# Attention and gated FFN on eight cores: the value bias moves behind attention, clears move to GpSimd, and batch 1's preparation moves ahead of the loop

### Which function is being tuned?

```python
def attn(x):                                   # D = 128, 16 heads of 8, 512 tokens
    qkv = x @ qkv_w.T + qkv_b
    q, k, v = split_into_heads(qkv)
    q, k = rope(q), rope(k)
    scores = einsum('bhid,bhjd->bhij', q, k) * 8 ** -0.5
    attn = softmax(where(causal, -inf, scores))
    out = einsum('bhij,bhjd->bhid', attn, v)   # then heads side by side
    return out @ proj_w.T + proj_b

def ffn(x):                                    # ternary weights times a scale, hidden 512
    h = silu(lin(x, w1)) * lin(x, w2)
    h = gelu(lin(h, h1)); h = gelu(lin(h, h2))
    return lin(h, w3)

x = x + layernorm(attn(layernorm(x)))
x = x + layernorm(ffn(layernorm(x)))
```

### What was edited?

The value bias is no longer added to V by GpSimd; it is added per partition as the turned attention outputs leave PSUM (the rows of a softmax sum to one). The query and key bias comes by DMA on all partitions instead of by a multiply. GpSimd clears batch 1's V and the last key slot instead of ScalarE. Batch 1's statistics, centring, turn and first QKV multiply come ahead of the loop, and its other steps earlier. PE's first multiplies are 14 of zeros instead of 6 of ones. Batch 1's x and the FFN weights are loaded without a wait for batch 0's x, behind it in the queue. ScalarE writes both copies of a high part of batch 1 in one instruction.

```diff
-LOW_SUMS = (13, 20, 42, 47, 53, 58, 64, 69)
+LOW_SUMS = (11, 12, 20, 47, 53, 58, 64, 69)
-XN1_STEP, QKV1_STEPS = 6, (7, 8, 9, 10)
-HIGH0_STEPS = {2: 4, 3: 10}
-CLEAR_STEP = 11
-ROPE_STEPS = (14, 15, 21, 25)
-K_STEPS, Q_STEPS = (24, 26, 29, 32), (33, 34, 35, 37)
+QKV1_STEPS = (6, 7, 9)
+HIGH0_STEPS = {2: 4, 3: 8}
+ROPE_STEPS = (14, 15, 18, 23)
+SPLITS1 = {19: (0, 0), 22: (0, 1), 25: (1, 0), 27: (1, 1), 29: (1, 2), 31: (1, 3), 34: (0, 2), 36: (0, 3)}
-    at = {-1: ["bias", "xn0", "xm0"] + [f"qkv0{t}" for t in range(TILES)] + ["q0", "k0", "copy0"]}
+    at = {-1: ["xn0", "xm0"] + [f"qkv0{t}" for t in range(TILES)] + ["xn1", "q0", "k0", "copy0", "qkv10"]}
-WARM_FIRST = 6
-WARM = {"q0": 20}
-WARM_LAST = 8
+WARM_FIRST = 14
+WARM = {"q0": 16}
 # sync queue
             sp.dma_start(x_sb[:, 0, 0:half], x_in[0][:, 0:half]).then_inc(x_in_sem[0], 16)
-            sp.dma_start(bias_row, qkv_b).then_inc(bias_in, 16)
-            sp.wait_ge(x_in_sem[0], 16 * 2)
             sp.dma_start(x_sb[:, 1], x_in[1]).then_inc(x_in_sem[1], 16)
...
 # GpSimd, ahead of the loop
+            inverse_root("in1")
+            for name in ("xn0", "xm0"):
+                pool.wait_ge(f_full[f_bank(name)], f_uses(name))
+            nc.gpsimd.tensor_tensor(xn[:], x_sb[:, 1], meanvar[:, :, 0:1].to_broadcast([P, TILES, D]),
+                                    ALU.subtract).then_inc(ln_done, 1)
+            nc.gpsimd.memset(v_sb[:, 1], 0.0).then_inc(v_cleared, 1)
...
+            nc.gpsimd.memset(alone_all[:, (KRING - 1) * PER * TOKENS:].bitcast(F32), 0.0).then_inc(last_cleared, 1)
-            for t in range(TILES):
-                v_bias(t)
 # TensorE
-            pe.wait_ge(ones_made, 1)
+            pe.wait_ge(blank_made, 1)
             for _ in range(WARM_FIRST):
-                nc.tensor.matmul(bank_o[:, 0:P], all_ones[:], all_ones[:], start=True, stop=True)
+                nc.tensor.matmul(bank_o[:, 0:P], blank, blank, start=True, stop=True)
-            keep_warm(WARM_LAST)
 # ScalarE
-            act.dma_start(ropes[:].rearrange("p t c -> p (t c)"), rope).then_inc(consts_in, 16)
+            for dst, src in ((ropes[:].rearrange("p t c -> p (t c)"), rope), (qkvb[:], qk_b)):
+                act.dma_start(dst, src).then_inc(consts_in, 16)
-            clear_v(slice(0, half))
-            nc.scalar.activation(qkvb[:], banks[:, F_BANKS[f_bank("bias")], 0:3 * D],
-                                 ACT.Copy).then_inc(f_empty[f_bank("bias")], 1)
                 if n == 0:
-                    clear_v(slice(half, TILES))
+                    leave("xn1")
+                    leave_v0(1)
+                    leave_v0(2)
-            for t in range(TILES - 1, 0, -1):
-                leave_v0(t)
+            leave_v0(TILES - 1)
+            leave("qkv10")
-                if s == CLEAR_STEP:
-                    clear_keys(2)
+                    nc.scalar.activation(oT[:], banks[:, F_BANKS[b]], ACT.Identity, bias=v_bias[:]).then_inc(f_empty[b], 1)
 # VectorE
+            dve.wait_ge(x_in_sem[1], 16)
+            row_stats(x_sb[:, 1], range(TILES))
             dve.wait_ge(ln_rstd, NORMS.index("in0") + 1)
+            norm_moments(NORMS.index("in1"))
+            dve.wait_ge(consts_in, 16 * 2)
...
-            dve.wait_ge(x_in_sem[1], 16)
-            row_stats(x_sb[:, 1], range(1))
             leave_first_k()
-            row_stats(x_sb[:, 1], range(1, TILES))
-            norm_moments(NORMS.index("in1"))
```

More of the change, by code:

```diff
@@ L62 @@
 EARLY_BANKS = {"qkv00": BANK_E, "qkv01": BANK_E + 1, "qkv02": BANK_E + 2, "q0": BANK_S, "k0": BANK_S + 1,
-               "copy0": BANK_E, "xm0": BANK_S, "bias": BANK_S + 1, "xn1": BANK_E, "qkv10": BANK_E + 1, "qkv11": BANK_E + 2, "qkv12": BANK_E,
+               "copy0": BANK_E, "xm0": BANK_S, "xn1": BANK_S + 2, "qkv10": BANK_E + 1, "qkv11": BANK_E + 2, "qkv12": BANK_E,
                "qkv13": BANK_E + 1}
@@ L78 @@
 HIGH_STEPS = (33, 40, 51, 62)
-LOW_SUMS = (13, 20, 42, 47, 53, 58, 64, 69)
+LOW_SUMS = (11, 12, 20, 47, 53, 58, 64, 69)
 FIRST_HIGHS, FIRST_LOWS = 4, 4
 HIGHS0, ROPES0 = FIRST_HIGHS + 2 * (GROUPS - 1), GROUPS - 1
-XN1_STEP, QKV1_STEPS = 6, (7, 8, 9, 10)
-HIGH0_STEPS = {2: 4, 3: 10}
-CLEAR_STEP = 11
-ROPE_STEPS = (14, 15, 21, 25)
-K_STEPS, Q_STEPS = (24, 26, 29, 32), (33, 34, 35, 37)
+QKV1_STEPS = (6, 7, 9)
+HIGH0_STEPS = {2: 4, 3: 8}
+ROPE_STEPS = (14, 15, 18, 23)
+SPLITS1 = {19: (0, 0), 22: (0, 1), 25: (1, 0), 27: (1, 1), 29: (1, 2), 31: (1, 3), 34: (0, 2), 36: (0, 3)}
+SPLIT_ORDER = list(SPLITS1.values())
+KEYS_SPLIT = 1 + max(n for n, (i, _) in enumerate(SPLIT_ORDER) if i)
+LOW_BEHIND = 1
 GATE_BANKS = ((BANK_F, BANK_S + 2), (BANK_S, BANK_S + 1))
@@ L127, in side_work @@
             put(STEPS * u - 10, f"k{u}")
-    put(XN1_STEP, "xn1")
-    for t in range(TILES):
-        put(QKV1_STEPS[t], f"qkv1{t}")
+    for t in range(1, TILES):
+        put(QKV1_STEPS[t - 1], f"qkv1{t}")
     for step, name in ((ON0_STEP, "on0"), (PROJ0_STEP, "proj0"), (FLAG_STEP, "flag"), (XT0_STEP, "xt0")):
@@ L158, in f_uses, with build @@
     return sum(f_bank(other) == f_bank(name) for other in before) + more
-def build(nc, x_in, qkv_w, proj_w, qkv_b, proj_b, ffn_w, ffn_s, rope, out):
+def build(nc, x_in, qkv_w, proj_w, qk_b, v_b, proj_b, ffn_w, ffn_s, rope, out):
     ctx = ExitStack()
@@ L175, in build @@
         wproj = sb("wproj", [P, D])
-        qkvb = sb("qkvb", [P, 3 * D])
+        qkvb = sb("qkvb", [P, 2 * D])
         projb = sb("projb", [P, D])
@@ L212, in build @@
         oT_rows = sb("oT_rows", [P, TOKENS])
+        blank = oT_rows[:, 0:P]
         rden = sb("rden", [P, TILES, PAIR * PER])
@@ L226, in build @@
         scales = sb("scales", [P, 4 * KT + 1])
+        v_bias = sb("v_bias", [P, 1])
         half12 = sb("half12", [P, 2 * KT])
@@ L230, in build @@
         qk = (qk0[:], work[:, 8 * TOKENS:].rearrange("p (t a d) -> p t a d", t=TILES, a=2))
-        bias_row = work[0:1, 6 * TOKENS:6 * TOKENS + 3 * D]
         any_lo = sb("any_lo", [P, 2 * W_PIECES])
@@ L254, in build @@
         wqkv_in = sem("wqkv_in")
-        bias_in = sem("bias_in")
         consts_in = sem("consts_in")
         ones_made = sem("ones_made")
+        blank_made = sem("blank_made")
         x_centred = sem("x_centred")
         qk_left = sem("qk_left")
-        v_biased = sem("v_biased")
         lo_rest = sem("lo_rest")
@@ L266, in build @@
         alone_cleared = sem("alone_cleared")
+        last_cleared = sem("last_cleared")
         w_in = [sem(f"w_in{n}") for n in range(W_PIECES)]
@@ L360, in _ @@
                 sp.dma_start(ffn_f32[:, piece], ffn_w[:, piece]).then_inc(w_in[n], 16)
-            for dst, src in ((wproj, proj_w), (projb, proj_b)):
+            for dst, src in ((wproj, proj_w), (projb, proj_b), (v_bias, v_b)):
                 sp.dma_start(dst[:], src).then_inc(proj_in, 16)
@@ L368, in _ @@
                 if u < KRING:
-                    sp.wait_ge(alone_cleared, u)
+                    sp.wait_ge((alone_cleared, last_cleared)[u - 1], 1)
                 sp.wait_ge(f_empty[f_bank(name)], f_uses(name))
@@ L429, in rope_tile @@
                 pool.wait_ge(rope_pool, 4 * n)
-                v = v_sb[:, 1, t, :, 0:PER * ROWS].rearrange("p g (j r) -> p g j r", r=ROWS)[:, :, :, 0:HD]
-                nc.gpsimd.tensor_tensor(v, v, qkvb[:, 2 * D:3 * D].rearrange("p (g j d) -> p g j d", g=GROUPS, j=PER),
+                nc.gpsimd.tensor_tensor(qk[1][:, t], qk[1][:, t], qkvb[:].rearrange("p (a d) -> p a d", a=2),
                                         ALU.add).then_inc(bias_added, 1)
-                nc.gpsimd.tensor_tensor(qk[1][:, t], qk[1][:, t], qkvb[:, 0:2 * D].rearrange("p (a d) -> p a d", a=2),
-                                        ALU.add).then_inc(bias_added, 1)
-                pool.wait_ge(bias_added, 2 * (t + 1))
+                pool.wait_ge(bias_added, t + 1)
                 source, dst, part = (by_head(x) for x in (qk[1][:, t], rot[:, t], turned[:, 0]))
@@ L476, in low_rest @@
                                         ALU.subtract).then_inc(lo_rest, 1)
[L478 to L486, removed]
+            inverse_root("in1")
[4 more added lines that the diff above has]
+            nc.gpsimd.memset(v_sb[:, 1], 0.0).then_inc(v_cleared, 1)
+            pool.wait_ge(v_cleared, 1)
+            nc.gpsimd.memset(ones_col[:, 1], 1.0).then_inc(consts_made, 1)
+            pool.wait_ge(consts_in, 16 * 2)
             pool.wait_ge(rope_dve, 8)
@@ L491, in _ @@
             low_rest(0, 1)
[L493 to L498, removed]
             rope_group(3)
@@ L531, in _ @@
                 if s == PROJ0_STEP:
-                    pool.wait_ge(proj_in, 16 * 2)
+                    pool.wait_ge(proj_in, 16 * 3)
                     pool.wait_ge(f_empty[f_bank("proj0")], f_uses("proj0"))
@@ L593, in side @@
                     pe.wait_ge(f_empty[b], f_uses(name, 0))
[L594 to L598, removed]
+                if name in ("xn0", "xm0"):
                     for t in range(TILES // 2):
@@ L624, in side @@
```

(59 more changed lines are left out.)

### Where does the old version spend its time?

One profiled execution on the slowest core, in us unless ns is written; L12 is line 12 of the kernel. 1 busy time (PEld: TensorE's weight loads), 2 busy tenths in 40 slices (PEclk: granted clock), 3 DMA queues, 4 the chain that ended last, 5 costly groups with the idle time before them and its releaser, 6 DMA issues.

```text
span 165.5 us, 2893 instructions; the slowest of 8 cores (163.9 to 165.5 us)
## 1 busy us (share of the span) xinstructions
PE 147.1 (89%) x900; PEld 102.7 (62%) x900; DVE 123.5 (75%) x468; ACT 117.9 (71%) x244; POOL 77.1 (47%) x119
## 2 busy tenths in 40 slices
PE   7998984899889999999999997999999999999920
PEld 6477652785555676675574653475588767788910
DVE  5477979477997898897867977749569539467872
ACT  4757869678869989889797476585555497874810
POOL 7408996697970514233053953517662470302020
PEclk9999999659999999999999999999999999999996
DMA  4798020200207152523320000000000000000102
GB/s 124 215 298 281 5 69 0 63 2 0 63 4 207 33 178 63 169 54 80 116 63 2 4 0 0 0 0 4 0 0 0 0 0 4 0 2 0 63 4 67
DMA packets 4242, 9.26 MB, mean 56 GB/s; under 512 B 897, under 2 KB 2178, under 8 KB 4226
## 3 DMA queue, kind: packets, MB, share of 16 engines
q1 hardware_dynamic: 3218, 5.78, 12.3%
q0 software_dynamic: 576, 2.88, 5.6%
q10 hardware_dynamic: 432, 0.39, 0.9%
HBM read 6.69 MB, written 0.52 MB: 44 GB/s over the span
## 4 chain that ended last, share of the span: by engine, by line
PE 57%; DVE 16%; ACT 11%; issue 8%; POOL 4%; POOLq 1%; DVEq 0%; ACTq 0%
PE banks L681 11%; PE banks L719 8%; PE banks L697 8%; PE banks L752 7%; PE banks L753 6%; PE banks L581 5%; DVE banks L1266 5%; PE banks L617 3%; DVE work L1323 2%; PE banks L569 2%; DVE work L1320 2%; PE banks L575 1%; DVE qrows_all L1328 1%; POOL rstd L403 1%; ACT work L983 1%
## 5 line engine op out<-in xcount | busy, mean ns | idle before, releaser
L1266 DVE CUSTOM_DVE_ANT_0 banks<-banks,later 128x128 f32<-128x128 f32 (+3 forms) x128 | 59.5, 515 | 11.1 <-PE banks L681 10.7
L924 ACT ACTIVATE probs<-banks 128x512 f32<-128x512 f32 (+1 forms) x88 | 45.8, 561 | 6.9 <-PE banks L697 6.5
L681 PE MATMUL banks<-alone_all,qT_all 128*128 128x512 f32 (+1 forms) x88 | 40.6, 465 | 2.2 <-DVE rowmax L1266 1.9
L526 POOL TENSOR_SCALAR_AFFINE_SELECT probs<-probs 128x512 f32<-128x512 f32 x32 | 20.2, 637 | 36.9 <-ACT probs L924 36.8
L697 PE MATMUL banks<-qT_exp,alone_all 128*128 128x128 f32 (+3 forms) x128 | 35.6, 338 | 0.9 <-issue 0.7
L681 PEld LDWEIGHTS banks<-alone_all,qT_all 128*128 128x128 f32 x88 | 17.5, 200 | 18.5 <-DVE rowmax L1266 12.1
L697 PEld LDWEIGHTS banks<-qT_exp,alone_all 128*128 128x128 f32 x128 | 23.6, 202 | 4.4 <-issue 1.9
L719 PE MATMUL banks<-probs,v_sb 128*32 128x128 f32 (+3 forms) x256 | 22.2, 441 | 0.7 <-DVE o_tok L1294 0.4
L1266 DVE DVE_READ_ACCUMULATOR2_ANT rowmax<- 128x1 f32 x128 | 17.7, 138 | 0.0
L403 POOL TENSOR_TENSOR rstd<-veps,neg_half 128x4 f32<-128x4 f32 x6 | 6.5, 1078 | 22.0 <-DVE veps L1189 22.0
L753 PE MATMUL banks<-alone_all,w_hi 128*128 128x512 f32 (+1 forms) x48 | 16.3, 354 | 0.0
(11 more groups left out here) (145 smaller groups left out, 276.6 us busy)
## 6 DMA issues: line engine op xcount, KB each, us to landing
ffn_f<-ffn_w SPq DMA_DIRECT2D x4, 704.0 KB, 8.5
w_hi<-ffn_w POOLq DMA_DIRECT2D x4, 704.0 KB, 5.1
alone_all<-kT_flat SPq DMA_DIRECT2D x28, 64.0 KB, 2.0
out<-x_sb SPq DMA_DIRECT2D x4, 128.0 KB, 2.0
x_sb<-x SPq DMA_DIRECT2D x1, 256.0 KB, 3.0
wqkv<-qkv_w ACTq DMA_DIRECT2D x1, 192.0 KB, 2.9
x_sb<-x ACTq DMA_DIRECT2D x1, 128.0 KB, 2.2
x_sb<-x SPq DMA_DIRECT2D x1, 128.0 KB, 2.9
```

The lines of the kernel that those rows point to most:

```text
L526: nc.gpsimd.affine_select(out=diag, in_=diag, compare_op=ALU.is_ge, fill=0.0, base=0, pattern=[[0, PER], [1, P]], channel_multiplier=-1).t ...
L681: nc.tensor.matmul(banks[:, BANK_S + n % SRING, 0:len(heads) * nk], qT_max[:, u % 2, qt * P:nk], kT[:, u % KRING, heads[0]:heads[-1] + 1, ...
L924: nc.scalar.activation(probs[:, kt, heads[0]:heads[-1] + 1, 0:nq], banks[:, BANK_E + n % ERING, 0:len(heads) * nq].rearrange("p (h n) -> p ...
L1266: last = nc.vector.tensor_tensor_reduce(score, score, later[:, (TILES - 1 - qt) * P:], 1.0, MASKED, ALU.add, ALU.max, rowmax[:, b, qt, hea ...
```

### How fast was the old version?

| | |
|---|---|
| time, median of 3 runs | 167.85 us (167.67 to 168.3) |
| the profiled execution's own time | 167.44 us |
| its span, slowest core | 165.5 us (163.9 to 165.5) |
| PE busy | 147.1 us (89%) |
| VectorE (DVE) busy | 123.5 us (75%) |
| ScalarE (ACT) busy | 117.9 us (71%) |
| GpSimd (POOL) busy | 77.1 us (47%) |

### What did the forecast say?

Bound for the first 30 us by how soon PE gives VectorE score banks, later by PE and VectorE running nearly full in fixed order. Gains 1.8 + 0.7 + 1.3 + 0.8 - 0.5 = 4.1 us gave 163.8 us, range 161.5 to 166.8.

### Faster or slower?

The kernel now needs 1.2% more time.

The changed kernel took 169.85 us (median), the kernel before 167.72 us in the same comparison: a ratio of 1.0121, 95% interval 1.0104 to 1.0138. The forecast was 163.8 us. The profiled execution took 169.62 us, its span is 167.8 us on the slowest core. A few executions of any of these kernels run at a lower granted clock on some cores and take about 10 us longer; the medians here count them, the ratios leave them out.

What follows compares the result with a forecast made beforehand.

Steps and rivals of the forecast that it cites:

- the added bias load and the earlier FFN loads: In the preamble: these loads were counted as costing nothing, the biases being wanted only after the QKV multiplies.
- The prediction's own way to a slower kernel: Longer warm-up delays turns by 2.3 us, clock rises no sooner and falls again: about 169 us; slower overall given 0.09.
- the clear taken from in front of the key copy: ScalarE's 1.90 us clear of the last key slot, ahead of unit 2's key copy, moves to GpSimd: minus 1.8 us.
- batch 1's QKV taken out of the way: VectorE's 0.96 us idle at 23.27 us, behind batch 1's turn and first QKV multiply, now before the loop: minus 0.7.
- the stretch at half clock: After PE's gap, clock 0.50 and VectorE busy 3.14 of 5 us; without the gap, minus 1.3 us.
- no fall of the clock would be left: In the loop: without PE's gap at unit 2's key copy, no fall of the granted clock; part of minus 1.3 us.
- The longer warm-up: At PE's start: fourteen multiplies last 6.8 us, delaying turns, but QKV multiplies may run at higher clock: plus 0.5 us.
- The statistics' 0.8 us: Batch 1's statistics leave the stretch ahead of the first row maximum, where three alone take 0.67 us: minus 0.8 us.

### Why was the prediction wrong, and what in it held?

**The main cause of the slowdown is the order of the loads.** The change issues the 2.8 MB of FFN weights from 1.7 us on, no longer after batch 0's x has landed, and at the same time turns the query and key bias from a 1.5 KB load and a multiply into a 128 KB load, fourth in ScalarE's queue. The bias took 11.3 us to land, at 13.5 us; VectorE waited 4.65 us for it, and the first row maximum came at 21.52 us instead of 16.73. With the wait on x put back, and nothing else, the bias took 3.9 us and the kernel 165.42 us instead of 169.85 (0.985 of the kernel before instead of 1.012). With only the FFN loads held until the bias had landed it took 164.70 us. The Trainium skill (DMA: Bandwidth & Descriptors, "Queues, rings and completion order") says that the two issuing queues have rings on the same 16 DMA engines, and that an engine takes turns between them by packets. The trace agrees: from 6 to 10.2 us ScalarE's queue moved 219 packets and SyncE's 221, but 0.15 against 1.12 MB, and the QKV weights, the rope tables and the bias all landed later (6.2, 8.5 and 11.3 us) though their own queue had nothing large in it.

**The step that failed** is "the added bias load and the earlier FFN loads I count as nothing, since the biases are wanted only after the QKV multiplies". The need was right, at about 8.9 us; the landing was never estimated. An even split of the bandwidth would not have shown the harm either: the four loads of ScalarE's queue are 0.5 MB, and at half of the 307 GB/s that the changed kernel moved from 9.7 to 13.6 us they need 3.3 us. They got far less than half: an eighth of the bytes from 6 to 10.2 us, and 0.08 beside 1.00 MB from 10.2 us, when the rope tables had landed, to 13.6. A partition's row of the bias is 1 KB long, one of an FFN piece 5.5 KB (704 KB over 128), so turns taken row by row would leave it about a seventh. The equal packet counts speak for that reading, but no run here changed the row lengths. Early FFN loads alone, in the kernel before, cost 0.3% (168.13 against 167.59 us), because the rope tables, the last small load there, landed at about 8.6 us, and VectorE read 0.19 us later than before. The large bias load with the bulk held back landed at 6.1 us, before VectorE wanted it. It is the pair that costs.

The prediction's own way to a slower kernel gave about 169 us, close to the measured 169.85. That is luck: it rested on the longer row of first multiplies, which was not the cause.

**The loop's gains held, about in size.** The prediction gave 1.8 us for the clear taken from in front of the key copy, 0.7 for batch 1's QKV taken out of the way, 1.3 for the stretch at half clock: 3.8 us. From the first row maximum to the last unit's split the changed kernel needed 80.4 us (21.52 to 101.88) where the one before needed 84.1 (16.73 to 100.80): 3.7 us won (3.4 on the mean of the eight cores). PE's wait for the key copy fell from 2.83 to 0.54 us, and VectorE is busy for 4.96 of 5 us from 30 to 35 us instead of 3.14. That the sum came out so close is in part luck: the 80.4 us hold two stretches at a lower clock and two new waits (1.07 and 1.41 us) that the prediction did not have, and no run measured the three terms apart.

**That no fall of the clock would be left** was wrong. The granted clock is 0.79 from 16.7 to 25 us, right behind PE's 4.56 us of idleness for the bias, and 0.68 from 40 to 45 us, where PE also waits 1.07 us for a mask that GpSimd makes behind batch 1's rope. In the profile with the FFN loads held until the bias had landed it is 1.00 through both stretches on all eight cores, although PE waits 1.24 us for the same mask at 38.2 us (1.00 there too). So the wait alone does not explain the second fall, and its cause stays open.

**The longer warm-up had the wrong sign.** For fourteen first multiplies on PE instead of six I gave plus 0.5 us, with a worst case of plus 2.3 (its own numbers give 2.4). With the loads held back, six first multiplies instead of fourteen made the kernel 2.4 us slower (167.09 us at 0.9952 of its before, against 0.9811): the eight QKV records took 5.49 us instead of 2.85, that is 0.69 us each against 0.36. But these 2.4 us are not what the longer row gains over the kernel before: there the bias multiply kept PE at work behind its six, from 3.99 to 5.63 us, where PE idles for 2.06 us with six in the changed kernel, and the QKV multiplies took 4.15 us. On the mean of the eight cores they end at 10.8 us in the kernel before and at 10.2 us with fourteen first multiplies, the FFN loads held back and the function table loaded early. So I estimate from these profiles that the new start of PE's work gains about 0.6 us. The fourteen themselves lasted 4.84 to 6.32 us in the profiles, not 6.8, since their later ones ran faster.

**The statistics' 0.8 us did not arrive.** I had batch 1's statistics leave the stretch ahead of the first row maximum for 0.8 us. They held up at most 0.35 us: in the kernel before, PE's first score bank was done at 16.38 us (15.91 plus 0.47) and the row maximum read it at 16.73. With the FFN loads held until the bias had landed, the first row maximum started at 17.58 us, 0.85 us later than before. ScalarE's clear of V used to be its first function and took the table load at 2.21 us; with the clear gone the load of 1.28 us stands between the first turn and its copy (7.47 us in that profile). The Trainium skill (ScalarE: Activation LUTs, "What ACT_TABLE_LOAD costs") has 1283 ns for it. The trace agrees. With the load taken off by an early copy of one column, the first row maximum came at 16.30 us, on the mean of the eight cores 0.9 us earlier than without, of which 0.6 us are left at the last split of the maxima. The times can't show it (0.9785 of the kernel before, 0.9719 to 0.9851, against 0.9811, 0.9774 to 0.9847).

**Left open:** the span of the slowest core grew by 2.3 us, of which 1.08 are there at the last split of the maxima and 1.5 at the last write of x (163.32 against 161.80 us). Most of what seems missing comes from comparing two different cores: on the mean of the eight the span grew by 2.4 us, and 1.9 are there at the last split. The remaining half microsecond, in the FFN and behind it, I did not follow up.

### What carries over to other kernels?

When bulk loads are moved forward, list every small load that is in flight with them, and price its landing with far less than half of the bandwidth, above all the last one in its queue; a wait that seems to serve nothing may be what keeps the bulk out of the way. When work leaves an engine, ask what it did by being first (here, the function table was loaded early), and whose list the work goes to. A gain in a loop is only seen once the preamble's last arrival is not later than it was.

### What did the hardware show that I had not expected?

- The small loads of one queue slow down with the bulk of another, and the later in their queue the more: 192 KB from 2.9 to 6.2 us, 64 KB behind it from 3.5 to 8.5 us, 128 KB behind that 3.9 us with the bulk held back and 11.3 us with it. The two queues moved equal numbers of packets (219 and 221 from 6 to 10.2 us), but the small loads' packets held an eighth of the bytes.
- The granted clock of the profile is 1.00 from 8 to 15 us with six first multiplies and with fourteen, while the same QKV records took 0.69 us in one kernel and 0.36 in the other. The records' own pace, not the clock row, shows there what level PE is at; that the level is behind the factor of 1.9 is my reading of it.
- Eight more multiplies of zeros at the very start are worth 2.4 us of 165, although they hold the first turns back by 0.9 us (7.01 against 6.11). They take the place of the bias multiply that kept PE at work before the change.
- A clear of 1.75 us that the chain view put on the chain cost nothing when it was taken away: the rope step behind it moved by 0.07 us (24.10 to 24.03; 0.2 us on the mean of the cores), because the engine had another wait ending at the same time.
